# Neighbour-gather network, one core: the 65 leftover points stacked, unit 2's low parts by an adding DMA, and the squared norms' row in float32r

## The chip, the cores and the metric

One core of one Trainium2 chip runs the kernel, of the eight that the chip has. The metric is the time of one execution on the device in microseconds (us), the median of three runs for the kernel before. The engines are called as in the profile: PE is TensorE (PEld its weight loads), DVE is VectorE, ACT is ScalarE, POOL is GpSimd, SP is SyncE.

## The reference

There are 4 batches. `ctx_4096` (4 x 1601 x 512) holds 512 points of 1601 coordinates each, `x` (4 x 256 x 512) the features of these points, and `fside` four 256 x 256 weights. The same computation runs twice, the second time on the result of the first:

```python
sq = jnp.sum(xyz * xyz, axis=1)
d2 = sq[:, :, None] + sq[:, None, :] - 2.0 * jnp.einsum('bdn,bdm->bnm', xyz, xyz)
_, idx = jax.lax.top_k(-d2, k)                       # k = 8 nearest points
for i in range(NUM_BLOCKS):                          # 4 blocks
    p = _lrelu(points)
    g = _group_point(p, idx_t)
    c = jnp.einsum('oi,bin->bon', w_center[i], p)
    gn = jnp.einsum('oi,bikn->bokn', w_neighbor[i], g)
    points = (c + gn.sum(axis=2)) / (K + 1.0) + points
```

Both weights are the same array, so one layer is a product with the weight, followed by a product with a 0/1 matrix that marks each point and its 8 neighbours (`adj`).

## The kernel before

**Phase 1, the neighbours.** For each batch b the Gram matrix of the 512 points is summed over 1601 coordinates. These come as six units k = 0 to 5 of 256 coordinates (two tiles of 128 rows) and a unit 6 of 65 rows (1601 = 12 x 128 + 65), called the rest. Float32r products keep fewer bits than float32, so each unit is split into a high part (`g_high`, written by ACT), a low part (`g_low`) and a combination of both (`g_mixed`, by DVE). PE sums high by high and low by low into the main banks (`main_products`, L326) and mixed by mixed into the mixed banks (`mixed_products`, L352). Each tile takes four matmuls, one for each block row of the symmetric result (`ROWS`, 256 to 384 columns). The low part comes from DVE (`points_low`, L656), or, for the units in `BY_DMA` = (1, 3, 5) of batches 1 to 3, from an adding DMA: ACT writes minus the scaled high part (L539), and POOL issues a DMA that adds the coordinates to it from memory (L292).

When a batch is summed, ACT copies the main banks (`copy_main`, L542: four copies, which free the banks for the next batch's first products), DVE adds the mixed banks (`gram_rows`, L707) and takes the diagonal (`diagonals`, L716, into `half_diag`). A matmul of ones by `half_diag` spreads the squared norms over all rows (`square_row`, L377, in float32), DVE makes the distances (`distances`, L723), PE turns the lower blocks (`turn_distances`, L388), ACT copies those to their place (`copy_low`, L548), DVE finds the eight nearest (`neighbours`, L731), ACT turns the found places to marks (`neighbour_marks`, L557), DVE adds the points themselves (`add_selves`), SP transposes by DMA (L251), and ACT copies the result to `adj` (`copy_adj`, L565). All of this runs for batch b-1 while PE sums batch b.

**Phase 2, the layers.** 32 steps (8 layers x 4 batches, in an interleaved list `STEPS`): ACT makes the leaky ReLU and its high part (`relu_parts`), POOL the low part (`relu_low`), DVE the mixed one; PE multiplies with the weight (`y_main`, L400, and `y_mixed`, L423), ACT and DVE split the result (`y_high`, `y_remainder`, `y_low`), PE multiplies with `adj` (`out_step`, L437), DVE updates the state. Step 0 begins inside batch 3 of phase 1.

**What sets the order.** Every engine runs its own list, written out by hand, strictly in order, and waits on semaphores. A waiting instruction holds up all behind it in that engine's list. A batch's first matmuls wait for `copy_main` of the batch before:

```python
FREED = (2, 2, 3, 4)
if b > 0 and k == 0 and t == 0:
    pe.wait_ge(main_copied, (b - 1) * NB + FREED[n])
```

so the fourth of them waits for the fourth copy. On ACT, `copy_main(b)` stands at the end of this list for batch b (L613 to L631): the parts of units 5 and 6 of batch b, `copy_low(b-1)`, `copy_adj(b-2)` (in batch 1 the four scaled weights `w_low`, L622), then the parts of units 0 to 3 of batch b+1 with the marks between. SP loads a unit of the next batch as soon as the products and the mixed part of the same unit are done (`load_unit`, L231).

## Time and profile before

| what | value |
|---|---|
| median of 3 runs | 322.07 us (321.73 to 323.11) |
| the profiled execution's own time | 321.73 us |
| its span in the profile | 319.9 us |
| PE busy | 314.8 us (98%) |
| DVE busy | 251.7 us (79%) |
| ACT busy | 172.6 us (54%) |
| POOL busy | 94.0 us (29%) |
| granted PE clock | 1.00 of full speed throughout |

The span is what the profile shows from the first to the last instruction. The execution's own time is 1.8 us longer; what lies around the span belongs to no instruction. PE works in phase 1 up to about 108 us, in phase 2 after it. Batches 1, 2 and 3 begin on PE at 29.88, 54.39 and 78.91 us, and the first product with `adj` at 110.62 us. An engine's busy share is an average; what counts for the end is which instruction PE waits for.

### The profile page before, as it was taken

To read this page: it belongs to the slowest core of one execution; us is meant where nothing else is said; L and a number is where in the kernel's file an instruction comes from. 1 tells how busy PE (TensorE), PEld (TensorE's weight loads), DVE (VectorE), ACT (ScalarE), POOL (GpSimd) and SP (SyncE) were. 2 spreads that over 40 slices of the span, in tenths; PEclk is the share of its full clock that TensorE was granted. 3 is DMA by queue.
4 is the path that set the end of the run, shared out by engine and by line. 5 is a ranking of instruction groups with operands and counts; after the bars stand their busy time and mean duration, and the time that the engine had idled before them with its cause. 6 is when DMAs were issued, how large, how long until landed. Compare 5 with 4: busy or idle time off the path is not lost.

```text
span 319.9 us, 5033 instructions
## 1 busy us (share of the span) xinstructions
PE 314.8 (98%) x1974; PEld 287.5 (90%) x1974; DVE 251.7 (79%) x333; ACT 172.6 (54%) x255; POOL 94.0 (29%) x85
## 2 busy tenths in 40 slices
PE   8999999999999899999999999999999999999996
PEld 6999999999999688898888988888888988889885
DVE  3995799899899969998777767777776767767674
ACT  4557387388377346546584455444554455544530
POOL 2011111101126304433344333443344333443330
PEclk9999999999999999999999999999999999999999
DMA  7979959988950300000300000000000000000113
GB/s 251 315 284 198 267 166 223 237 283 190 261 92 1 66 2 0 2 0 2 66 1 2 1 3 0 0 0 2 0 2 0 2 0 0 2 0 2 67 67 134
DMA packets 17313, 25.52 MB, mean 80 GB/s; under 512 B 9476, under 2 KB 10756, under 8 KB 17288
## 3 DMA queue, kind: packets, MB, share of 16 engines
q1 hardware_dynamic: 15992, 20.46, 21.3%
q0 software_dynamic: 1296, 4.72, 8.2%
q8 instruction: 16, 0.26, 0.3%
q14 instruction: 9, 0.07, 0.1%
HBM read 20.98 MB, written 2.10 MB: 72 GB/s over the span
## 4 chain that ended last, share of the span: by engine, by line
PE 96%; DVE 2%; DMA 1%; issue 0%; ACT 0%; DVEq 0%
PE wide L444 38%; PE wide L323 29%; PE wide L417 18%; PE wide L433 9%; DMA raw<-in_ctx_dram 1%; PE wide L385 1%; PE wide L392 1%; PE wide L373 1%; DVE gram L713 0%; DVE y_lo L757 0%; DVE r_mixed L690 0%; PE wide L396 0%; DVE half_diag L720 0%; ACT g_high L527 0%; DVE state L765 0%
## 5 line engine op out<-in xcount | busy, mean ns | idle before, releaser
L301 POOL TENSOR_TENSOR r_low<-relu,r_high 128x512 fp32r<-128x512 f32 x64 | 83.7, 1331 | 135.7 <-ACT r_high L593 135.7
L444 PE MATMUL wide<-adj,y_hi 128*128 128x512 f32 (+1 forms) x260 | 101.8, 393 | 1.2 <-DVE y_lo L757 1.2
L444 PE MATMUL wide<-adj,y_lo 128*128 128x512 f32 (+1 forms) x260 | 101.7, 393 | 0.0
L598 ACT CAST y_hi<-wide 128x1024 fp32r<-128x1024 f32 x32 | 32.6, 1018 | 89.2 <-PE wide L417 89.2
L750 DVE TENSOR_TENSOR y_rest<-wide,y_hi 128x1024 f32<-128x1024 f32 x32 | 39.1, 1223 | 30.3 <-ACT y_hi L598 30.2
L765 DVE SCALAR_TENSOR_TENSOR state<-wide,state 128x512 f32<-128x512 f32 (+1 forms) x65 | 44.1, 678 | 20.0 <-PE wide L444 19.9
L444 PEld LDWEIGHTS wide<-adj,y_hi 128*128 128x128 f32 x260 | 49.0, 188 | 10.7 <-issue 2.0
L444 PEld LDWEIGHTS wide<-adj,y_lo 128*128 128x128 f32 x260 | 48.9, 188 | 8.7
L593 ACT ACTIVATE r_high<-relu 128x512 fp32r<-128x512 f32 x64 | 40.6, 634 | 2.0
L590 ACT ACTIVATE relu<-state 128x512 f32<-128x512 f32 x64 | 40.2, 627 | 1.5 <-POOL r_low L301 1.5
L757 DVE SCALAR_TENSOR_TENSOR y_lo<-wide,y_rest 128x1024 fp32r<-128x1024 f32 x32 | 39.1, 1222 | 0.0
L690 DVE SCALAR_TENSOR_TENSOR r_mixed<-r_low,r_high 128x1024 fp32r<-128x1024 f32 x32 | 38.9, 1216 | 0.2 <-POOL r_low L301 0.2
L433 PEld LDWEIGHTS wide<-w_mixed,r_mixed 128*128 128x128 f32 x256 | 34.5, 188 | 2.9
L417 PEld LDWEIGHTS wide<-w_high,r_high 128*128 128x128 f32 x256 | 34.6, 188 | 2.6
L417 PE MATMUL wide<-w_low,r_low 128*128 128x256 f32 x256 | 35.5, 281 | 0.0
L417 PE MATMUL wide<-w_high,r_high 128*128 128x256 f32 x256 | 35.4, 280 | 0.0
L433 PE MATMUL wide<-w_mixed,r_mixed 128*128 128x256 f32 x256 | 35.3, 280 | 0.0
L323 PE MATMUL wide<-g_high 128*128 128x256 f32 x192 | 34.4, 322 | 0.3 <-ACT g_high L527 0.3
L530 ACT ACTIVATE g_high<-raw 128x1024 fp32r<-128x1024 f32 x23 | 23.9, 1064 | 17.5 <-DMA raw<-in_ctx_dram 17.5
L417 PEld LDWEIGHTS wide<-w_low,r_low 128*128 128x128 f32 x256 | 32.4, 188 | 0.2 <-POOL r_low L301 0.2
L323 PE MATMUL wide<-g_low 128*128 128x256 f32 x192 | 32.2, 310 | 0.0
L323 PE MATMUL wide<-g_mixed 128*128 128x256 f32 x192 | 31.5, 310 | 0.0
(57 smaller groups left out, 285.7 us busy)
## 6 DMA issues: line engine op xcount, KB each, us to landing
raw<-in_ctx_dram SPq DMA_DIRECT2D x23, 512.0 KB, 5.5
g_low<-in_ctx_dram POOLq DMA_DIRECT2D x9, 512.0 KB, 7.9
state<-in_x_dram SPq DMA_DIRECT2D x4, 512.0 KB, 8.9
out_dram<-state SPq DMA_DIRECT2D x3, 512.0 KB, 2.8
w_raw<-in_fside_BxSxS_dram SPq DMA_DIRECT2D x1, 1024.0 KB, 7.8
rest_raw<-in_ctx_dram SPq DMA_DIRECT2D x4, 130.0 KB
raw<-in_ctx_dram SPq DMA_DIRECT2D x2, 256.0 KB, 3.2
turned<-nbr SPq DMA_TRANSPOSE x16, 3.1
```

The source lines that it names most:

```text
L301: nc.gpsimd.tensor_tensor(r_low[:, n % 3, h, :], relu[:, h, :], r_high[:, n % 3, h, :].bitcast(fp32), ALU.subtract).then_inc(r_low_ready, 1)
L323: return nc.tensor.matmul(sums_of(i, first), part[t][:, i * P:(i + 1) * P], row_of(i, part[t]), start=(start and i < NB - 1), stop=(stop a ...
L417: mm = nc.tensor.matmul(wide[main_at(s)][:, q * C:(q + 1) * C], part[:, s % 3, h, q * P:(q + 1) * P], weights[:, w, h, :], start=(part is ...
L433: mm = nc.tensor.matmul(dst, r_mixed[:, s % 3, h, q * P:(q + 1) * P], w_mixed[:, w, h, :], start=(h == 0), stop=(h == CH - 1))
L444: mm = nc.tensor.matmul(bank[to][:, cols], part[:, s % 2, q, h * P:(h + 1) * P], adj[:, b, q, cols], start=(q == 0 and part is y_hi), stop ...
L590: nc.scalar.activation(relu[:, h, :], state[:, b, h, :], ACT.Prelu, alpha=SLOPE)\
L593: nc.scalar.mul(r_high[:, n % 3, h, :], relu[:, h, :], LEAN).then_inc(r_high_ready, 1)
L598: nc.scalar.copy(y_hi[:, s % 2, :, :], wide[main_at(s)][:, :].rearrange("p (q o) -> p q o", q=NB))\
L690: nc.vector.scalar_tensor_tensor(r_mixed[:, n % 3, :, :], r_low[:, n % 3, :, :].bitcast(fp32), -SHIFT, r_high[:, n % 3, :, :].bitcast(fp32 ...
L750: nc.vector.tensor_tensor(y_rest[:, :, :], wide[main_at(s)][:, :].rearrange("p (q o) -> p q o", q=NB), y_hi[:, s % 2, :, :].bitcast(fp32), ...
L757: nc.vector.scalar_tensor_tensor(y_lo[:, s % 2, :, :], wide[MIXED][:, :].rearrange("p (q o) -> p q o", q=NB), UNMIX, y_rest[:, :, :], op0= ...
L765: nc.vector.scalar_tensor_tensor(state[:, b, h, cols], bank[at][:, cols], SHARE, state[:, b, h, cols], op0=ALU.mult, op1=ALU.add).then_inc ...
```

## The change

1. **The rest is stacked** (all batches). In place of four matmuls on the 65 high rows and four on the 65 low rows, POOL copies 64 high rows and 64 low rows by two DMAs into one tile `rest_both` of 128 rows, for four matmuls. The 65th row's high and low go by two small DMAs into rows 65 to 68 of `rest_left`, the mixed rows by one more into its rows 0 to 64, and ACT scales rows 64 to 68 into `rest_mixed` (`last_rows`); the four mixed matmuls of the rest then take 69 rows.
2. **Unit 2 joins `BY_DMA`**: in batches 1 to 3 ACT writes minus its high part, POOL issues the adding DMA, DVE's `points_low(b, 2)` is gone.
3. **Square rows of batches 0 to 2 in float32r**: ACT copies `half_diag` to a float32r tile (`diagonal_high`), POOL subtracts (`diagonal_low`), PE multiplies twice. They stand after `main_products(b, 2)` instead of before it, and `turn_distances` after `main_products(b, 3)` instead of before it. The square row of batch 3 is as before.
4. **Orders**: on ACT `copy_adj` moves back, behind unit 0 of the next batch (in batch 3 behind `relu_parts(0)`; in step 1 of phase 2 it comes ahead of `copy_low(3)`); in batch 0 weights 0 and 1 come ahead of batch 1's parts; on DVE the distances, the rest and the neighbours change places, two weights' mixed parts come early, and `y_low(0)` comes ahead of `relu_mixed(1)`.

PE in batch 1, between the square row and the turning of the distances (`half_diag` the halved diagonal, `dist` the distances, `ident` a unit matrix), before:

```order
L385 MATMUL wide<-half_diag,ones 128x512 [waits diag_ready,w_rest_ready,w_high_ready]
L323 MATMUL wide<-g_high 128x256 [waits g_high_ready_2]
...
L323 MATMUL wide<-g_low 128x256 [waits g_low_ready_2]
...
L323 MATMUL wide<-g_mixed 128x256 [waits g_mixed_ready_1]
...
L392 MATMUL wide<-ident,dist 128x128 [waits dist_ready]
```

and of the kernel after:

```order
L443 MATMUL wide<-diag_high,ones_r 128x512 [waits ones_r_ready,diag_high_ready,w_rest_ready,w_high_ready]
L445 MATMUL wide<-diag_low,ones_r 128x512 [waits diag_low_ready]
L373 MATMUL wide<-g_mixed 128x256 [waits g_mixed_ready_1]
...
L373 MATMUL wide<-g_high 128x256 [waits g_high_ready_3]
...
L373 MATMUL wide<-g_low 128x256 [waits low_landed_3]
...
L457 MATMUL wide<-ident,dist 128x128 [waits dist_ready]
```

The 16 main matmuls of unit 2 now stand ahead of the square row, and those of unit 3 ahead of the turning: both moved back by one unit of the list.

ACT in batch 2, from the copies of turned distances to the copies of the Gram rows (`copy_main`), before:

```order
L555 COPY dist<-wide 128x256
L568 CAST adj<-turned 128x1024 x2
L530 ACTIVATE g_high<-raw 128x1024 x2
L539 ACTIVATE g_low<-raw 128x1024
L562 ACTIVATE nbr<-marked 128x1024
L530 ACTIVATE g_high<-raw 128x1024 x2
L539 ACTIVATE g_low<-raw 128x1024
L546 COPY gram<-wide 128x256
```

and of the kernel after:

```order
L640 COPY dist<-wide 128x256
L596 ACTIVATE g_high<-raw 128x1024
L653 CAST adj<-turned 128x1024 x2
L596 ACTIVATE g_high<-raw 128x1024
L616 ACTIVATE g_low<-raw 128x1024
L647 ACTIVATE nbr<-marked 128x1024
L596 ACTIVATE g_high<-raw 128x1024
L616 ACTIVATE g_low<-raw 128x1024
L624 ACTIVATE rest_mixed<-rest_left,factors 5x512
L596 ACTIVATE g_high<-raw 128x1024
L616 ACTIVATE g_low<-raw 128x1024
L631 COPY gram<-wide 128x256
```

Between the same two places there is one more low part and the small scaling of `rest_mixed`.

POOL after its constants (batch 0's copies, then batch 1), in the kernel after; before, this stretch held only the DMAs of `g_low`:

```order
L331 DMA rest_both<-rest_parts 64x512
L333 DMA rest_both<-rest_parts 64x512
L337 DMA rest_left<-rest_parts 2x1x512 x2
L339 DMA rest_left<-rest_mixed 65x512
L314 DMA g_low<-in_ctx_dram 128x1024 x3
L322 TENSOR_TENSOR diag_low<-half_diag,diag_high 128x512
L314 DMA g_low<-in_ctx_dram 128x1024
```

Five DMAs and one subtraction were added to each batch's list.

The diff, cut to its core:

```diff
-    BY_DMA = (1, 3, 5)
+    BY_DMA = (1, 2, 3, 5)
...
+            def diagonal_low(b):
+                pool.wait_ge(diag_high_ready, b + 1)
+                if b > 0:
+                    pool.wait_ge(sq_row_ready, b)
+                nc.gpsimd.tensor_tensor(diag_low[:, :], half_diag[:, :], diag_high[:, :].bitcast(fp32), ALU.subtract)\
+                    .then_inc(diag_low_ready, 1)
+            def rest_copies(b):
+                if b > 0:
+                    pool.wait_ge(main_summed, b * NB)
+                pool.wait_ge(g_high_ready[PAIRS], b + 1)
+                pool.dma_start(rest_both[0:HALF, :], rest_high[0:HALF, :]).then_inc(rest_both_landed, 16)
+                pool.wait_ge(g_low_ready[PAIRS], b + 1)
+                pool.dma_start(rest_both[HALF:P, :], rest_low[0:HALF, :]).then_inc(rest_both_landed, 16)
+                if b > 0:
+                    pool.wait_ge(mixed_summed, b * NB)
+                for first in (REST, REST + 2):
+                    pool.dma_start(rest_left[first:first + 2, :], rest_parts[HALF:REST, :, :]).then_inc(last_rows_landed, 16)
+                pool.wait_ge(g_mixed_ready[PAIRS], b + 1)
+                pool.dma_start(rest_left[0:REST, :], rest_mixed[0:REST, :]).then_inc(rest_left_landed, 16)
             def relu_low(n):
...
+            rest_copies(0)
             for b in range(1, B):
                 for k in BY_DMA:
+                    if k == 5:
+                        diagonal_low(b - 1)
                     points_low(b, k)
+                rest_copies(b)
             for n in range(B * LAYERS):
                 relu_low(n)
...
+                if k == PAIRS:
+                    pe.wait_ge(rest_both_landed, 32 * (b + 1))
+                    for i in ROWS:
+                        product(i, [rest_both], 0, MAIN_BANK, start=False, stop=True).then_inc(main_summed, 1)
+                    return
                 high, low = tiles_of(k, g_high, rest_high), tiles_of(k, g_low, rest_low)
                 for t in range(len(high)):
...
+                    pe.wait_ge(rest_scaled, b + 1)
+                    for i in ROWS:
+                        nc.tensor.matmul(sums_of(i, MIXED_BANK), rest_left[0:LEFT, i * P:(i + 1) * P],
+                                         row_of(i, rest_mixed[0:LEFT, :]), start=False, stop=(i != ROWS[0]))\
+                            .then_inc(mixed_summed, 1)
+                    return
                 mixed = tiles_of(k, g_mixed, rest_mixed)
                 pe.wait_ge(g_mixed_ready[k], b + 1)
...
-                pe.wait_ge(diag_ready, b * NB + NB)
-                nc.tensor.matmul(bank[SQ_BANK][:, :], ones[:, :], half_diag[:, :], start=True, stop=True)\
-                    .then_inc(sq_row_ready, 1)
+                    pe.wait_ge(ones_r_ready, 1)
+                if b < B - 1:
+                    pe.wait_ge(diag_high_ready, b + 1)
+                    nc.tensor.matmul(bank[SQ_BANK][:, :], ones_r[:, :], diag_high[:, :], start=True, stop=False)
+                    pe.wait_ge(diag_low_ready, b + 1)
+                    nc.tensor.matmul(bank[SQ_BANK][:, :], ones_r[:, :], diag_low[:, :], start=False, stop=True)\
+                        .then_inc(sq_row_ready, 1)
+                else:
+                    pe.wait_ge(diag_ready, b * NB + NB)
+                    nc.tensor.matmul(bank[SQ_BANK][:, :], ones[:, :], half_diag[:, :], start=True, stop=True)\
+                        .then_inc(sq_row_ready, 1)
             def turn_distances(b):
...
                 else:
                     main_products(b, 1)
                     mixed_products(b, 0)
+                main_products(b, 2)
+                if b > 0:
                     square_row(b - 1)
-                main_products(b, 2)
                 mixed_products(b, 1)
+                main_products(b, 3)
                 if b > 0:
                     turn_distances(b - 1)
-                main_products(b, 3)
                 mixed_products(b, 2)
                 if b == 0:
...
+            def diagonal_high(b):
+                if b > 0:
+                    act.wait_ge(sq_row_ready, b)
+                    act.wait_ge(diag_low_ready, b)
+                act.wait_ge(diag_ready, b * NB + NB)
+                nc.scalar.copy(diag_high[:, :], half_diag[:, :]).then_inc(diag_high_ready, 1)
             def points_parts(b, k):
                 points_high(b, k)
+                if b > 0 and k == 5:
+                    diagonal_high(b - 1)
                 if by_dma(b, k):
                     act.wait_ge(g_high_ready[k], parts_up_to(b, k))
                     nc.scalar.mul(unit(k, g_low, rest_low), unit(k, raw, rest_raw), -LEAN)\
                         .then_inc(minus_high_ready[k], 1)
+            def last_rows(b):
+                act.wait_ge(factors_set, 3)
+                act.wait_ge(last_rows_landed, 32 * (b + 1))
+                act.wait_ge(rest_left_landed, 16 * (b + 1))
+                nc.scalar.mul(rest_mixed[HALF:LEFT, :], rest_left[HALF:LEFT, :], factors[HALF:LEFT, 0:1])\
+                    .then_inc(rest_scaled, 1)
             def copy_main(b):
...
+            act.wait_ge(consts_ready, 1)
+            nc.scalar.copy(ones_r[:, :], ones[:, :]).then_inc(ones_r_ready, 1)
             for k in range(UNITS):
                 points_high(0, k)
+            weights_high(0)
+            weights_high(1)
             points_parts(1, 0)
             points_parts(1, 1)
-            weights_high(0)
-            weights_high(1)
             points_parts(1, 2)
             points_parts(1, 3)
+            last_rows(0)
             weights_high(2)
             weights_high(3)
...
                 points_parts(b, 5)
                 points_parts(b, 6)
                 copy_low(b - 1)
-                if b >= 2:
-                    copy_adj(b - 2)
                 if b == 1:
                     for l in range(BLOCKS):
                         act.wait_ge(w_rest_ready, l + 1)
                         nc.scalar.mul(w_low[:, l, :, :], w_raw[:, l, :, :], SHIFT).then_inc(w_ready, 1)
                 if b < B - 1:
                     points_parts(b + 1, 0)
+                    if b >= 2:
+                        copy_adj(b - 2)
                     points_parts(b + 1, 1)
                     neighbour_marks(b - 1, 0)
                     points_parts(b + 1, 2)
+                    last_rows(b)
                     points_parts(b + 1, 3)
                     copy_main(b)
                     neighbour_marks(b - 1, 1)
                     points_parts(b + 1, 4)
                 else:
                     relu_parts(0)
+                    copy_adj(b - 2)
                     neighbour_marks(b - 1, 0)
                     relu_parts(1)
+                    last_rows(b)
                     copy_main(b)
                     neighbour_marks(b - 1, 1)
...
                 points_mixed(b, 1)
                 points_low(b, 2)
-                distances(b - 1)
                 points_mixed(b, 2)
-                points_low(b, 3)
                 points_low(b, 4)
                 points_mixed(b, 3)
-                points_low(b, 5)
-                neighbours(b - 1, 0)
-                neighbours(b - 1, 1)
+                distances(b - 1)
                 points_low(b, 6)
                 points_mixed(b, 6)
                 points_mixed(b, 4)
+                neighbours(b - 1, 0)
+                neighbours(b - 1, 1)
                 neighbours(b - 1, 2)
                 neighbours(b - 1, 3)
                 points_mixed(b, 5)
                 if b < B - 1:
                     points_low(b + 1, 0)
                     points_mixed(b + 1, 0)
-                    weights_mixed(2 * b - 2)
-                    weights_mixed(2 * b - 1)
+                    if b == 1:
+                        for l in range(2, BLOCKS):
+                            weights_mixed(l)
                 else:
                     relu_mixed(0)
             add_selves(B - 2)
             y_remainder(0)
             gram_rows(B - 1)
             diagonals(B - 1)
+            y_low(0)
             relu_mixed(1)
-            y_low(0)
             for s in range(1, B * LAYERS):
                 y_remainder(s)
                 if s == 1:
```

## Rows read from the trace of the kernel before

**Rows 1.** Page: busy time by engine (share of the span), instructions.
```profile
PE 314.8 (98%) x1974; PEld 287.5 (90%) x1974; DVE 251.7 (79%) x333; ACT 172.6 (54%) x255; POOL 94.0 (29%) x85
```

**Rows 2.** Timeline of PE, batch 2: start us, us, line, operation, count.
```profile
54.39 1.33 PE L323 MATMUL wide<-g_high 128*128 128x256 f32 x8
...
60.28 1.02 PE L385 MATMUL wide<-half_diag,ones 128*128 128x512 f32 x2
...
62.32 1.34 PE L323 MATMUL wide<-g_low 128*128 128x256 f32 x8
...
75.36 0.75 PE L323 MATMUL wide<-rest_low 65*128 65x256 f32 x4
75.94 2.53 PE L323 MATMUL wide<-g_mixed 128*128 128x256 f32 x16
...
78.91 1.33 PE L323 MATMUL wide<-g_high 128*128 128x256 f32 x8
```

**Rows 3.** Timeline of ACT, batch 2; idle time before a row in brackets.
```profile
65.31 0.27 ACT L551 COPY dist<-wide 128x128 f32<-128x128 f32 x1 [5.97 <-PE wide L392]
...
66.16 2.03 ACT L568 CAST adj<-turned 128x1024 fp32r<-128x1024 bf16 x2
68.06 2.04 ACT L530 ACTIVATE g_high<-raw 128x1024 fp32r<-128x1024 f32 x2
70.13 1.06 ACT L539 ACTIVATE g_low<-raw 128x1024 fp32r<-128x1024 f32 x1
71.09 1.04 ACT L562 ACTIVATE nbr<-marked 128x1024 bf16<-128x1024 f32 x1
...
74.07 1.06 ACT L539 ACTIVATE g_low<-raw 128x1024 fp32r<-128x1024 f32 x1
75.79 1.42 ACT L546 COPY gram<-wide 128x256 f32<-128x256 f32 x4 [0.67 <-PE wide L323]
77.07 1.09 ACT L562 ACTIVATE nbr<-marked 128x1024 bf16<-128x1024 f32 x1
```

**Rows 4.** Timeline of ACT, batch 0.
```profile
26.27 1.06 ACT L573 ACTIVATE w_high<-wide 128x512 fp32r<-128x512 f32 x2
27.22 1.41 ACT L546 COPY gram<-wide 128x256 f32<-128x256 f32 x4
```

**Rows 5.** Timeline of DVE, batch 0: the last mixed part.
```profile
20.34 0.69 DVE L681 SCALAR_TENSOR_TENSOR rest_mixed<-rest_low,rest_high 65x512 fp32r<-65x512 f32 x1
```

**Rows 6.** Timeline of PE: batch 0 to 1, and the first adjacency product.
```profile
25.68 0.83 PE L323 MATMUL wide<-rest_high 65*128 65x256 f32 x4
...
29.88 1.33 PE L323 MATMUL wide<-g_high 128*128 128x256 f32 x8
...
110.62 0.47 PE L444 MATMUL wide<-adj,y_hi 128*128 128x512 f32 x1 [1.18 <-DVE y_lo L757]
```

**Rows 7.** Timeline of ACT, batch 3.
```profile
84.45 1.06 ACT L530 ACTIVATE g_high<-raw 128x1024 fp32r<-128x1024 f32 x1 [4.49 <-DMA raw<-in_ctx_dram]
...
92.57 0.66 ACT L590 ACTIVATE relu<-state 128x512 f32<-128x512 f32 x1
...
102.54 1.04 ACT L598 CAST y_hi<-wide 128x1024 fp32r<-128x1024 f32 x1
```

**Rows 8.** Timeline of DVE, batch 3.
```profile
105.21 1.69 DVE L713 SCALAR_TENSOR_TENSOR gram<-wide,gram 128x256 f32<-128x256 f32 x4 [0.18 <-PE wide L323]
...
108.12 1.22 DVE L690 SCALAR_TENSOR_TENSOR r_mixed<-r_low,r_high 128x1024 fp32r<-128x1024 f32 x1
109.26 1.21 DVE L757 SCALAR_TENSOR_TENSOR y_lo<-wide,y_rest 128x1024 fp32r<-128x1024 f32 x1
```

**Rows 9.** Page: one kind of DMA, KB each, median us to landing.
```profile
g_low<-in_ctx_dram POOLq DMA_DIRECT2D x9, 512.0 KB, 7.9
```

**Rows 10.** Timeline of POOL, batch 3.
```profile
94.05 5.84 POOL L301 TENSOR_TENSOR r_low<-relu,r_high 128x512 fp32r<-128x512 f32 x3 [6.29 <-ACT r_high L593]
```

**Rows 11.** Page: the time of the DMA engines by kind, one row.
```profile
q0 software_dynamic: 1296, 4.72, 8.2%
```

53 lines of the change are left out of this document (38 added, 15 removed).

## The prediction

> **What bounds the kernel now.** I read the busy times first: PE works 98% of the span [rows 1], so what PE doesn't do is saved, and what PE waits for is lost. The waits come next: behind its start-up PE waits once, 1.18 us ahead of the first product with `adj`, for `y_lo` [rows 6]. Then PE's timeline of one batch: batch 2 runs from 54.39 to 78.91 with no wait, 24.52 us [rows 2]. ACT is the engine to look at beside it, since PE's next batch waits for `copy_main`. ACT starts `copy_low` at 65.31, works without a pause to 75.1, waits 0.67, and starts `copy_main` at 75.79 [rows 3]. So there are two loops round a batch: PE's own work, and PE to the turned distances, to ACT's list, to `copy_main`, to PE. The reader is to see which of the two is longer, and by how much.
>
> The second, before: with T the start of a batch on PE, `copy_low` starts at T + 10.92 (65.31 - 54.39). From there to where ACT is ready for `copy_main` it takes 9.72 us (74.07 + 0.96 - 65.31, the 0.96 being the step from a low part to the next, 70.13 to 71.09) [rows 2, 3]. The fourth copy ends 1.42 after the first starts, and PE needs it only for its fourth matmul, 0.44 after the batch's start (three matmuls of 0.148: the twenty from 75.94 to 78.91 take 2.97). I add 0.06 for the signal. So the next batch can start 1.04 after `copy_main`. Sum: 10.92 + 9.72 + 1.04 = 21.68 us, against PE's 24.52. ACT has 2.84 us of slack.
>
> **The change, part by part.**
>
> PE's work. The four `rest_low` matmuls go, 0.58 us (75.36 to 75.94), in each of four batches. The time of a matmul goes by its columns, 128 rows or 65 (0.148 in both, same rows), so the stacked four cost what the four high ones did, and 69 rows for 65 cost nothing. The square row costs 2.04 (60.28 to 62.32) less the 1.18 of the eight `g_high` matmuls in that stretch: 0.86. In its place stand two float32r matmuls of 512 columns. None of that shape is in these rows; by columns they take 2 x 512 / 320 (the mean of the 256 and 384 columns) x 0.148 = 0.47. The bounds: nothing saved at all (0.86), or all saved but one matmul (0.24). I take 0.47, thus 0.39 less in batches 1 to 3 [rows 2]. PE's own loop is 24.52 - 0.58 - 0.39 = 23.55 us. If PE stayed the bound, that gives 0.58 x 4 + 0.39 x 3 = 3.5 us.
>
> ACT's loop. The turning moves behind the 16 matmuls of unit 3, and unit 2's 16 move ahead of the square row without changing what lies before the turning: 2.36 later, 0.39 back, so `copy_low` starts at T + 12.89. Inside ACT's list one low part is added. High and low of one unit wait for each other (1.09 from high to low where two highs are 0.98 apart: 68.06, 70.13), so it costs 0.96 and 0.15 more, 1.11. `last_rows` on 5 rows of 512: the bounds are 0.25 (a copy of 128 columns, 0.27 busy) and 1.0 (1024 columns); a scaling of 512 columns takes some 0.6 [rows 3, 7], so 0.55. The list is 9.72 + 1.66 = 11.38 us long. The order of `copy_adj` within it changes nothing. The loop is 12.89 + 11.38 + 1.04 = 25.3 us [rows 2, 3]. That is longer than PE's 23.55: **PE waits about 1.75 us at the start of batches 2 and 3, for `copy_main`**, and a batch takes 0.8 us more than before. What hid ACT's list, 2.84 us of slack, is used up by 1.97 + 1.66, and PE comes 0.97 sooner. Batch 1, with the scaled weights in place of `copy_adj`, I take as the same.
>
> Batch 0. PE: 29.88 - 0.58 = 29.3 for batch 1 [rows 6]. ACT: `copy_main(0)` started at 27.22 directly behind the pair of weights (0.95) [rows 4]. The added low part and `last_rows(0)` push it by 1.66, and moving weights 0 and 1 ahead of batch 1's parts fills a part of a wait for data; it gives back between 0 and 0.95. I take 28.4, the middle, so batch 1 starts at 29.4: 0.45 sooner.
>
> DVE, POOL and the DMAs. DVE loses 1.22 x 3 us of low parts and waits for the square row; PE never waited for it in phase 1, so nothing of that is saved there. The diagonal's chain (ACT 0.6, POOL's subtraction 1.3 to 1.95) has from T + 4 to T + 8.25, where PE wants the square row: hidden. POOL's subtraction is like `r_low`, of which three took 5.84, 1.95 each [rows 10]. The Trainium skill ("SBUF — State Buffer", section Who interferes with whom) says that GpSimd and a DVE operation with two SBUF inputs shut each other out for a whole instruction; by it DVE would lose up to 1.3 us a batch to `diag_low`, which DVE, having lost 1.2 of low part, can bear. The five new DMAs of a batch are wanted late: `rest_both` at T + 19.9, and `rest_left` at T + 21.6, with `rest_mixed` made at about T + 12. In batch 0 it is close: `rest_mixed` is ready at 21.03 [rows 5], three issues of about 0.9 stand ahead of the last, so it goes at 23.0, and ACT wants it at 26.85. The landing is not shown for 130 KB; at the most it is the 7.9 of a 512 KB adding DMA [rows 9], 4.0 us late, at the least none. I take a quarter of 7.9 and some traffic, 3 us: in time. By the Trainium skill ("DMA: Bandwidth & Descriptors", section Anatomy of one DMA), 2.0 us and the bytes at 436 GB/s, it would be 2.3 us; the same rule gives 3.2 for a low DMA where the row has 7.9.
>
> Batch 3. It starts at 29.4 + 25.3 x 2 = 80.0, 1.1 later than before. ACT's list there: `copy_low` at 92.9, 0.85; `relu_parts(0)` 2.4 (four of 0.6); `copy_adj` 1.9; marks 0.95; `relu_parts(1)` 2.4; `last_rows` 0.55; `copy_main` 1.28; marks 0.96; so `y_hi(0)` starts at 104.2 (before 102.54) and ends at 105.25 [rows 3, 7]. Behind it DVE does `y_rest` 1.2, `gram_rows` and `diagonals` 2.91 (105.21 to 108.12), then `y_lo(0)` 1.2, which no longer stands behind `relu_mixed(1)` (1.14 gained), and PE starts 0.15 after: 110.7 [rows 6, 8]. PE's own work would be done by then: 80.0 + 27.2 for `y_main(1)`. Before it was 110.62. So 1.1 lost and 1.0 won back.
>
> Phase 2 behind it is unchanged. Sum: +0.1 us, that is 321.8 by the profiled execution's own 321.73, which lies 0.34 under the median of 322.07; against the median **322.2 us**.
>
> **The rivals.**
> - *ACT's list is covered after all* (PE bound throughout). For it: PE is at 98%, and each term of the ACT loop is a difference of some tenths. Against it: it takes 1.75 us less of a list of 11.4 whose instructions stand in the rows. Then batches 1, 2 and the start of 3 save 0.97 each with 0.45 of batch 0, and batch 3 ends 1.0 nearer: -3.9, 318.2 us. Half way, with 0.8 us of wait a batch, 320.2.
> - *A late transfer becomes the new wait* (slower). `diagonal_high` stands on ACT behind unit 5's high part, which waits for its data. In batch 3 that came at 84.45 [rows 7]; PE wants the square row at 80.0 + 8.25 = 88.3, and high part, diagonal, subtraction take 3.1 to 3.7. So it decides from an arrival after 84.6 on. The queue of POOL's DMAs took 8.2% of 319.9 us for nine, 2.9 us of all 16 engines each [rows 11]; one more ahead of that load makes it land at up to 87.3, 2.7 us late, and every such us goes through the turning, ACT's list and `y_hi` to the end. With that, 322.2 + 2.0 = 324.2. The load is issued some 1 us sooner than before, since DVE ends `g_mixed` of unit 5 sooner, which speaks against. The same cost comes if `rest_left(0)` lands late (up to +4.0).
> - *The change of work on DVE does nothing, and PE's saving is eaten exactly*: that is the forecast.
>
> **How the numbers follow.** A difference under 0.5% (1.6 us) can't be told from no change in this kernel. The forecast, ACT's loop near 25.3: 0.5, all within 0.5%. ACT covered, wholly or mostly: 0.26, of which 0.24 are below 320.5. A late transfer: 0.24, of which 0.21 are above 323.7. The few left over in both are within. So faster 0.24, same 0.55, slower 0.21. The range reaches to half of each rival, from 318.9 to 324.3.
>
> **What the profile after would show.** Right: PE waits ahead of the first matmuls of batches 2 and 3, released by ACT's `gram` copy, 1 to 2 us each; batch starts at about 29.4, 54.7 and 80.0; ACT has no wait ahead of `copy_main` in batches 1 and 2; `rest_both` takes four matmuls in 0.59; two square matmuls in 0.47; first `adj` product at 110.7. Wrong: a PE wait ahead of the square row or the turned distances, an ACT wait ahead of `last_rows`, or no PE wait at a batch's start.

## The result: slower by 1.2%, and what the profile after shows

The kernel after takes 327.22 us (median of 6 runs, 324.22 to 329.40), the kernel before 321.95 beside it (6 runs, 321.63 to 323.11). Two of the six runs of the kernel after count as slow (over 1.5% above its fastest), and the ratio, from the fast runs alone, is 1.0116, with an interval of 1.0088 to 1.0144. The forecast was 322.2 us and no difference, with a range up to 324.3: it was wrong. The profiled execution took 328.6 us with a span of 325.7, 5.8 above the span of before.

The page of the kernel after: busy time by engine, the granted clock in 40 slices of 8.1 us, two kinds of DMA queue, and the landings (as [rows 1, 9, 11]).

```profile
PE 313.4 (96%) x1958; PEld 285.8 (88%) x1958; DVE 247.6 (76%) x333; ACT 180.3 (55%) x266; POOL 110.3 (34%) x111
PEclk9999999799689999999999999999999999999999
q1 hardware_dynamic: 15992, 20.46, 21.4%
q0 software_dynamic: 3008, 7.91, 13.8%
g_low<-in_ctx_dram POOLq DMA_DIRECT2D x12, 512.0 KB, 9.1
rest_both<-rest_parts POOLq DMA_DIRECT2D x8, 128.0 KB, 7.0
rest_left<-rest_mixed POOLq DMA_DIRECT2D x4, 130.0 KB, 4.6
```

PE is busy for 1.4 us less and still ends later. The clock line has three low slices where before it had none. POOL's queue carries 7.91 MB for 4.72: a batch has five DMAs more there for the rest and, in batches 1 to 3, unit 2's as a sixth. An adding DMA lands after 9.1 us for 7.9. PE's timeline shows where the time went (idle time before a row, and its releaser, in brackets):

```profile
30.78 1.71 PE L373 MATMUL wide<-g_high 128*128 128x256 f32 x8 [0.83 <-ACT gram L631]
32.33 1.35 PE L373 MATMUL wide<-g_low 128*128 128x256 f32 x8
...
39.45 0.40 PE L443 MATMUL wide<-diag_high,ones_r 128*128 128x512 f32 x1
39.69 0.40 PE L445 MATMUL wide<-diag_low,ones_r 128*128 128x512 f32 x1
39.92 1.35 PE L373 MATMUL wide<-g_mixed 128*128 128x256 f32 x8
...
56.76 2.43 PE L373 MATMUL wide<-g_high 128*128 128x256 f32 x8 [1.84 <-ACT gram L631]
58.98 2.03 PE L373 MATMUL wide<-g_low 128*128 128x256 f32 x8
60.85 1.35 PE L373 MATMUL wide<-g_high 128*128 128x256 f32 x8
...
83.12 0.85 PE L409 MATMUL wide<-rest_mixed,rest_left 69*128 69x256 f32 x4 [1.47 <-ACT rest_mixed L624]
85.92 2.48 PE L373 MATMUL wide<-g_high 128*128 128x256 f32 x8 [1.95 <-ACT gram L631]
88.19 2.33 PE L373 MATMUL wide<-g_low 128*128 128x256 f32 x8
90.32 1.75 PE L373 MATMUL wide<-g_high 128*128 128x256 f32 x8
91.92 1.34 PE L373 MATMUL wide<-g_low 128*128 128x256 f32 x8
...
116.45 1.19 PE L498 MATMUL wide<-w_mixed,r_mixed 128*128 128x256 f32 x8 [0.61 <-DVE gram L804]
118.75 1.10 PE L450 MATMUL wide<-half_diag,ones 128*128 128x512 f32 x2 [1.11 <-DVE half_diag L813]
119.89 0.47 PE L509 MATMUL wide<-adj,y_hi 128*128 128x512 f32 x1
```

The waits of the forecast are there: 1.84 and 1.95 us at the starts of batches 2 and 3, released by the `gram` copy. What it did not have is beside them. The eight `g_low` matmuls that take 1.19 us from row to row behind batch 1's start (32.33 to 33.52) take 1.87 and 2.13 in batches 2 and 3. The windows say why (stretch, its length and PE's busy time, granted clock, DMA share, GB/s):

```profile
56.76:58.98 2.22, 2.22 (x8) 0.58 0.99 270
58.98:60.85 1.87, 1.87 (x9) 0.59 1.05 232
60.85:85.92 25.07, 21.65 (x146) 0.97 1.10 248
83.97:85.92 1.95, 0.00 (x1) 0.61 1.05 235
85.92:88.19 2.27, 2.27 (x8) 0.50 1.06 249
88.19:90.32 2.13, 2.13 (x9) 0.50 1.07 248
```

0.50 is the lower of the clock's two levels, 1.2 for 2.4 GHz. At batch 3 the clock had fallen already inside the wait (0.61 from 83.97 to 85.92, where PE did nothing), and PE had stood idle for 1.47 us shortly ahead of it. From 56.76 to 60.85 PE does in 4.09 us what takes 2.37 at full clock (32.33 to 34.70), and from 85.92 to 91.92 in 6.00 what takes 3.55: 4.2 us.

The first product with `adj` begins at 119.89 against 110.62 [rows 6], 9.3 us late. Of this, PE's waits from batch 0 on are 7.8 for 1.2 before, so 6.6; the clock is 4.2; the saved matmuls are -3.5, as predicted; 2.0 are left in small pieces (0.65 in batch 0 ahead of its last wait, 0.4 and 0.3 in groups right behind waits, the rest not traced). But from there to the end the kernel after needs 205.8 us (325.7 - 119.89), that before 209.3 (319.9 - 110.62): 3.5 come back in a phase where no instruction differs. Two questions, then: what makes phase 1 late, and what makes phase 2 short.

On the first, here is ACT in batch 2, to be held against [rows 3], and then SP's DMA issues there:

```profile
71.44 0.27 ACT L636 COPY dist<-wide 128x128 f32<-128x128 f32 x1 [8.00 <-PE wide L457]
...
74.35 1.06 ACT L596 ACTIVATE g_high<-raw 128x1024 fp32r<-128x1024 f32 x1 [1.93 <-DMA raw<-in_ctx_dram]
...
82.35 0.71 ACT L624 ACTIVATE rest_mixed<-rest_left,factors 5x512 fp32r<-5x512 f32 x1
...
85.14 1.39 ACT L631 COPY gram<-wide 128x256 f32<-128x256 f32 x4
```

```profile
58.82 6.25 SPq L273 DMA_TRANSPOSE turned<-nbr  x4
65.16 13.93 SPq L263 DMA_DIRECT2D raw<-in_ctx_dram  x6
```

ACT's list holds a wait of 1.93 us that was not there before: for batch 3's first unit. SP issues its load at 65.16, behind the transposes, and it lands 9.2 us later; the same load landed after 6.0 us before. Of the transposes the first goes out 2.06 us after the batch's start (58.82 - 56.76); before it was 1.04 (55.43 - 54.39), since they wait for marks that ACT makes behind its late `copy_main`. So the data come late for two reasons: a late list delays its own loads, and the loads take longer.

### The profile page after: what moved, and what is told of

It is laid out like the page before. It is cut to its first block, busy times and chain, and to the rows that moved or that the text cites. A ratio compares the mean times of both kernels' runs of the same rounds, so it can differ in the third digit from the quotient of the medians.

```text
span 325.7 us, 5053 instructions
## 1 busy us (share of the span) xinstructions
PE 313.4 (96%) x1958; PEld 285.8 (88%) x1958; DVE 247.6 (76%) x333; ACT 180.3 (55%) x266; POOL 110.3 (34%) x111
## 3 DMA queue, kind: packets, MB, share of 16 engines
q0 software_dynamic: 3008, 7.91, 13.8%
## 4 chain that ended last, share of the span: by engine, by line
PE 74%; ACT 12%; DMA 7%; issue 3%; SPq 2%; DVE 1%; DVEq 0%
PE wide L509 37%; PE wide L482 17%; PE wide L373 10%; PE wide L498 9%; DMA raw<-in_ctx_dram 7%; ACT g_high L596 3%; SPq L273 2%; ACT nbr L647 2%; ACT g_low L616 1%; ACT gram L631 1%; ACT adj L653 1%; ACT rest_mixed L624 1%; ACT relu L675 1%; ACT w_low L708 1%; DVE gram L804 0%
## 5 line engine op out<-in xcount | busy, mean ns | idle before, releaser
L347 POOL TENSOR_TENSOR r_low<-relu,r_high 128x512 fp32r<-128x512 f32 x64 | 82.4, 1310 | 128.6 <-ACT r_high L678 128.6
L373 PE MATMUL wide<-g_high 128*128 128x256 f32 x192 | 36.0, 333 | 5.1 <-ACT gram L631 4.6
L373 PEld LDWEIGHTS wide<-g_high 128*128 128x128 f32 x192 | 31.1, 205 | 6.8 <-issue 5.5
L482 PEld LDWEIGHTS wide<-w_high,r_high 128*128 128x128 f32 x256 | 33.9, 188 | 2.6
L498 PE MATMUL wide<-w_mixed,r_mixed 128*128 128x256 f32 x256 | 34.5, 277 | 0.6 <-DVE gram L804 0.6
L482 PE MATMUL wide<-w_high,r_high 128*128 128x256 f32 x256 | 34.5, 277 | 0.0
L482 PE MATMUL wide<-w_low,r_low 128*128 128x256 f32 x256 | 34.3, 276 | 0.0
L373 PE MATMUL wide<-g_low 128*128 128x256 f32 x192 | 33.9, 321 | 0.0
L772 DVE SCALAR_TENSOR_TENSOR g_mixed<-g_low,g_high 128x1024 fp32r<-128x1024 f32 x24 | 30.1, 1254 | 4.7 <-DMA g_low<-in_ctx_dram 4.3
```

Source lines behind the costliest of these rows:

```text
L347: nc.gpsimd.tensor_tensor(r_low[:, n % 3, h, :], relu[:, h, :], r_high[:, n % 3, h, :].bitcast(fp32), ALU.subtract).then_inc(r_low_ready, 1)
L373: return nc.tensor.matmul(sums_of(i, first), part[t][:, i * P:(i + 1) * P], row_of(i, part[t]), start=(start and i < NB - 1), stop=(stop a ...
L482: mm = nc.tensor.matmul(wide[main_at(s)][:, q * C:(q + 1) * C], part[:, s % 3, h, q * P:(q + 1) * P], weights[:, w, h, :], start=(part is ...
L498: mm = nc.tensor.matmul(dst, r_mixed[:, s % 3, h, q * P:(q + 1) * P], w_mixed[:, w, h, :], start=(h == 0), stop=(h == CH - 1))
```

## The experiments

All ratios are to the kernel before, run in turn with it on the same chip. Each profile is of one execution.

**1. The wait alone, and the wait filled.** `x2_wait_alone` is the kernel before with seven needless copies on ACT ahead of `copy_main` of batches 1 and 2:

```diff
+                    for n in range(7):
...
+                        nc.scalar.copy(spare[:, :, :], w_high[:, 0, :, :].bitcast(fp32)).then_inc(spare_done, 1)
                     copy_main(b)
```

> The kernel before, with seven scalings of nothing on ACT (128x512 copies into a spare tile, each behind the other, 4.6 us) ahead of the copies of the Gram rows in batches 1 and 2, nothing else. ACT's slack there is 2.84 us, so PE should wait 1.8 us at the start of batches 2 and 3. Theory: the wait costs twice, 1.8 us each and the clock's fall behind each (1.0 to 2.3 us in the changed kernel): +5 to +8 us on the span. Rival (a wait costs its own length alone): +3.5 us, and the granted clock stays at 1.00.

327.14 us, ratio 1.0160 (1.013 to 1.019), and a span 5.3 us longer, within the theory's 5 to 8. Its windows behind the two waits, of 1.35 and 1.69 us:

```profile
55.85:58.20 2.35, 2.35 (x14) 1.00 1.04 245
82.57:84.90 2.33, 2.33 (x9) 0.57 1.03 241
84.90:87.20 2.30, 2.30 (x13) 0.69 1.09 386
```

The clock held behind the first, which the theory didn't have, and fell behind the second. 3.0 us of waits moved the first product with `adj` by 5.4 us, to 115.99, with no other edit; 1.7 of it is the low clock (PE needs 4.09 us from 82.57 to 86.66 for what takes 2.37). So two waits at batch starts cost more than the 3.5 us that the change saves on PE. They don't make up the whole loss of the kernel after.

`x1_fill_wait` is the kernel after with 14 bf16 matmuls of ones in that wait, in batches 1 and 2:

```diff
+                if 0 < b < B - 1:
+                    pe.wait_ge(low_copied, b * NB)
+                    for _ in range(14):
+                        nc.tensor.matmul(bank[7][:, 0:2 * P], ones..., ones..., start=True, stop=True)
```

> The changed kernel, with 14 small bf16 matmuls of ones (256 columns, into a free bank) on PE behind the last products of batches 1 and 2, where PE waits for ACT's copies anyway. Theory (ACT's list ends late, PE waits 1.8 to 2.0 us, and the granted clock falls to its lower level afterwards, 0.58 to 0.50 for some 4 us): the waits for the copies stay where they are, at most as long as before less 1.5 us, the granted clock stays 1.00 after them, and the span falls by 3 to 4 us, the clock's part alone, to about 322. Rival (transfers that come late set the time, and the low clock only fills waits that would be there anyway): the batches start where they did, 56.8 and 85.9 us, and the time is the same within 1 us.

327.56 us, ratio 1.0127 (1.0058 to 1.0196): nothing gained over the kernel after in total, where the theory wanted 3 to 4 us. The profile shows that the clock holds, and why the total doesn't fall:

```profile
58.93 1.70 PE L558 MATMUL wide<-ones 128*128 128x256 bf16 x14
60.91 1.70 PE L373 MATMUL wide<-g_high 128*128 128x256 f32 x8 [0.28 <-ACT gram L636]
...
87.77 1.69 PE L373 MATMUL wide<-g_high 128*128 128x256 f32 x8 [0.39 <-ACT gram L636]
```

The clock is 1.00 behind both filled waits (60.91 to 63.30 and 87.77 to 90.20), and batch 2 takes 26.86 us for 29.16; a part of that is ACT's wait for data, 1.05 us for 1.93. But batch 1 began at 33.52 (30.78 in the kernel after), behind waits for `w_raw`, `rest_both` and ACT's `gram`, there the clock fell (0.77 from 33.52 to 36.00), and batch 1 took 27.39 us for 25.98. Up to there the instructions are those of the kernel after, and in two more runs for which that holds (`z1` and `y3` below) batch 1 begins at 32.95 and 33.09. So this start differs between executions by more than 2 us, and in time the filling is not shown to pay.

**2. Which DMAs are to blame.** `x3_no_unit_2` is the kernel after with `BY_DMA = (1, 3, 5)` again; `z6_unit_2_alone` is the kernel before with `BY_DMA = (1, 2, 3, 5)`; `x4_rest_alone` is the kernel before with the stacked rest alone (its functions as in the change, and the rest's parts on DVE ahead of the first two neighbours).

> The changed kernel with BY_DMA = (1, 3, 5) as before: unit 2's low parts by DVE again, all else as changed. Theory: ACT's list is 1.1 us shorter in each batch and the loop 24.2 instead of 25.3 us, against 23.5 of PE: the waits at the starts of batches 2 and 3 fall to about 0.7 us each, too short for the clock to fall much; the span falls by 5 us or more, to 320 or less. Rival (the added DMAs of the rest, not the low part, are what is late): waits stay within 0.5 us of the changed kernel's, span within 2 us of its 325.7.

322.64 us (10 runs), ratio 1.0015 (0.9997 to 1.0033), near the theory and against the rival. ACT's extra low part gone and one adding DMA less, PE waits 0.74 and 1.19 us, the clock stays at 1.00 (windows 56.00 to 59.00 and 81.90 to 86.00), and the first product with `adj` begins at 114.51. This takes away both, the list's 1.1 us and a DMA, and doesn't tell them apart; the next two runs add DMAs where ACT has slack.

> The kernel before with BY_DMA = (1, 2, 3, 5), nothing else. ACT's slack is 2.84 us and it gets 1.1 more, so by the ACT loop alone nothing changes: 319.9 us on the span, ratio 1.000. Theory of late transfers (each adding DMA more lets the loads and the transposes behind it land later): ACT waits for data or for the transposes in batch 2, and the time is 1 to 4 us longer. The stacked rest alone came out at 1.019, so I expect some of this here: +1.5 us.

331.45 us, ratio 1.0284 (1.0228 to 1.0339): 9 us, more than the whole change costs. PE starts batch 3 at 79.51, close to before. Then, first ACT; second SP, in the kernel before and here; third PE:

```profile
101.89 1.99 ACT L568 CAST adj<-turned 128x1024 fp32r<-128x1024 bf16 x2 [10.15 <-DMA turned<-nbr]
```
```profile
79.95 7.34 SPq L251 DMA_TRANSPOSE turned<-nbr  x4
81.56 13.05 SPq L251 DMA_TRANSPOSE turned<-nbr  x4
```
```profile
106.39 2.04 PE L417 MATMUL wide<-w_high,r_high 128*128 128x256 f32 x8 [4.84 <-ACT r_high L593]
```

SP needs 13.05 us to issue four transposes that took it 7.34 before, and they land after 17.4 us in place of 6.7 (medians). ACT stands 10.15 us at `copy_adj`, with the parts of step 0 queued behind it, which PE waits for. The theory of late transfers was right in kind, but it had 1 to 4 us, and in batch 2.

> The kernel before with the stacked rest alone (its copies on POOL, the scaling on ACT, and the rest's parts on DVE ahead of the first two neighbour searches so that the copies are in time); unit 2, the square row and the turned distances are where they were. Theory: ACT has 2.84 us of slack and gets 0.7 more work, PE comes 0.58 sooner, so nothing waits, and each batch saves 0.58 us: -2.3 us, 317.6 us on the span. Rival (the DMAs of the stacked rest are themselves late or hold up others): a wait of PE ahead of the stacked matmuls or of the scaled rows, and -1 us or less.

328.91 us, ratio 1.0190 (1.0134 to 1.0245). Again ACT waits for the transposes, in batch 2:

```profile
73.64 2.00 ACT L611 CAST adj<-turned 128x1024 fp32r<-128x1024 bf16 x2 [4.75 <-DMA turned<-nbr]
...
77.37 1.06 ACT L565 ACTIVATE g_high<-raw 128x1024 fp32r<-128x1024 f32 x1 [0.77 <-DMA raw<-in_ctx_dram]
```

The transposes of batch 2 land after 10.4 us here, 5.3 before. In batch 0, ACT gets batch 1's first data at 22.43 (19.04 before), and batch 1 begins at 32.67 for 29.88. My gain of 2.3 us was wrong, and the rival right: PE waits 0.35 us for `rest_both` and 1.12 for the scaled rows, and then 1.95 at batch 3's start, so there is a loss. So either set of POOL's DMAs, alone in the order of before, goes with late transposes, each in one batch of its profile: unit 2's in batch 3 (6.1 us for 5.3 in batch 2), the rest's in batch 2 (6.0 for 6.7 in batch 3). Together in the change's order they cost less than unit 2 alone, so they don't add.

**3. Whether the place in the list helps.** `w2_unit_2_adj_later` is `z6` with `copy_adj` moved back, in batch 2 behind unit 0's parts and in batch 3 behind `copy_main` (the latter is shown):

```diff
                     relu_parts(1)
                     copy_main(b)
+                    copy_adj(b - 2)
                     neighbour_marks(b - 1, 1)
```

> Before with unit 2's low part by the adding DMA, as in the earlier run that came to 1.0284, and copy_adj moved back as well: in batch 2 behind unit 0's parts, in batch 3 behind copy_main instead of ahead of relu_parts and marks. In the earlier run ACT stood 10.15 us at copy_adj in batch 3 for transposes that landed late, and the first product with adj began at 119.7, 9.1 us later than in before. My theory (late transfers cost what stands behind them in a list that runs in order): with copy_adj behind copy_main the same late landing costs next to nothing, the first product with adj begins between 110.5 and 114, and the ratio is 1.000 to 1.012. Rival (the adding DMA slows all transfers, and ACT then waits for something else, the batch's data or the marks): ACT's waits move but their sum stays, and the ratio stays above 1.018.

The ratio is 1.0173 (1.0096 to 1.0250), 4 runs from 325.70 to 332.53: between my range and the rival's. The first product with `adj` is at 118.77, against my 110.5 to 114, so I was mostly wrong:

```profile
103.30 1.06 ACT L562 ACTIVATE nbr<-marked 128x1024 bf16<-128x1024 f32 x1 [7.72 <-DMA turned<-nbr]
```

The next marks write the tile that the late transposes still read. The wait moved from `copy_adj` to them, 10.15 to 7.72 us. SP again needs 11.92 us for the four transposes, which land after 17.5, so this lateness is no accident of one execution, and a later place in ACT's list doesn't take it away.

**4. Other orders.** `z1_transposes_later` (the kernel after, SP's transposes behind two loads of batch 3) and `z2_turning_sooner` (PE turns the distances ahead of unit 3's main products instead of behind them, and DVE makes them ahead of unit 3's mixed part). PE's part of `z2`:

```diff
-                main_products(b, 3)
+                if b == 0:
+                    main_products(b, 3)
+                mixed_products(b, 2)
                 if b > 0:
                     turn_distances(b - 1)
-                mixed_products(b, 2)
+                    main_products(b, 3)
```

> The changed kernel with one move on SP: the four transposes of batch 0's marks stand behind the loads of units 0 and 1 of batch 3 instead of ahead of them. In the changed kernel unit 0's data for batch 3 are issued at 65.2 us behind the transposes and ACT waits 1.93 us for them in the middle of its list. Theory (two costs: ACT's longer list, and this late transfer, which adds to it): that wait goes, batch 3 starts 2 us sooner after batch 2 (27 us or less instead of 29.2), PE's wait ahead of the scaled rest rows goes too, and the time falls by 2 us or more. Rival (ACT's list alone): batch 3 starts where it did, within 0.5 us.

> The changed kernel with the turned distances one mixed unit behind the square row and ahead of unit 3's 16 matmuls (PE: main 2, square row, mixed 1, mixed 2, turning, main 3), so 1.18 us sooner, and the distances on DVE ahead of the mixed part of unit 3. Theory (the loop PE, turning, ACT's list, copies is what is too long): the waits at the starts of batches 2 and 3 fall by 1.2 us each, to 0.7 or so, the clock stays up, and the time falls by 3 to 5 us, to 322 or so. Rival (late transfers set the time): ACT only waits longer for its data, and the time falls by under 1 us.

`z1`: 1.0232 (1.0176 to 1.0289), a miss. Batch 2 takes 28.66 us for 29.16, as the rival had it. ACT then waits 1.31 us for the transposes instead of the data, and the clock fell at all three batch starts, the first of which lies ahead of the edit. `z2`: 324.89 us, 1.0084 (1.0058 to 1.0111), where 322 was forecast; its interval overlaps that of the kernel after, so a gain is not shown. The waits at the starts of batches 1 and 2 shrink to 0.25 and 0.64, which fits a shorter loop to ACT, but the data of batch 3 is then what ACT waits for, and PE behind it (2.46 us ahead of the scaled rows, 1.94 at batch 3's start):

```profile
71.78 1.06 ACT L598 ACTIVATE g_high<-raw 128x1024 fp32r<-128x1024 f32 x1 [4.09 <-DMA raw<-in_ctx_dram]
```

**5. What is good in the change.** `z5_square_row_and_y` puts the float32r square rows, PE's order as in `z2` and `y_low(0)` ahead of `relu_mixed(1)` on the kernel before, with no DMA added; `w3_square_row_y_adj` moves `copy_adj` back as well; `w1_turning_sooner_no_unit_2` is `z2` with `BY_DMA = (1, 3, 5)`.

> The kernel before with the float32r square rows alone and y_low(0) ahead of relu_mixed(1): no stacked rest, unit 2 by DVE. The square row stands behind unit 2's 16 matmuls, the turning behind the mixed products of unit 2, 0.8 us later than before, which ACT's slack of 2.84 us covers; ACT copies the diagonal ahead of unit 5's high part. Theory: PE saves 0.39 us in each of three batches and 1.1 us of its wait for y_lo: -2.3 us, ratio 0.993. Rival (the subtraction on POOL and the copy on ACT hold up others): no gain or a loss, with a wait of PE ahead of the square row.

> The square row in float32r, PE's order and y_low first, all on the kernel before, which came to 0.9966 of it, and now copy_adj moved back too, behind unit 0's parts in batch 2 and behind relu_parts(0) in batch 3, as in the change. By my theory the transposes land in time when no part of units 2 or 6 goes through POOL's queue, so copy_adj has no wait to lose and its place changes nothing: ratio 0.994 to 0.999. Rival (the transposes are close to late in this kernel too): some 0.5 to 1 us comes off, 0.991 to 0.995.

> The kernel after, with unit 2's low part on DVE again and PE's turning behind unit 2's mixed products instead of behind unit 3's. Each half was tried alone: the low part on DVE gave 1.0015 of before, with PE waits of 0.74 and 1.19 us for the gram copy at the starts of batches 2 and 3; the earlier turning gave 1.0084, with waits of 0.25 and 0.64 at the starts of batches 1 and 2, and 2.46 us at the end of batch 2 behind ACT's 4.09 us for batch 3's data. My theory (the lateness of ACT's list comes from the late turning, and the lateness of the data from the additional adding DMA): both are gone, PE waits under 0.5 us at each start, the granted clock stays at 1.00, and the 1.9 us of the two waits come off: a ratio of 0.990 to 0.997. Rival (the five DMAs of the stacked rest alone keep the transposes and the data of batch 3 late): ACT still waits over 1 us in its list, and the ratio is 1.00 or more.

All three came out a little ahead of the kernel before: 321.20 us and 0.9966 (0.9944 to 0.9989); 321.00 and 0.9962 (0.9940 to 0.9984), so no effect of `copy_adj`'s place shows here; 320.93 and 0.9955 (0.9924 to 0.9987). The 0.993 that I had for `z5` lies below its interval. `w1` hit its range by luck: it starts phase 2 at 111.79, 1.2 us later than before, and its gain is the shorter phase 2 (205.8), which my theory for it didn't have. ACT waits 2.54 us for batch 3's first data, as its rival had it, with no adding DMA for unit 2, so these data come late without that DMA too:

```profile
69.24 1.06 ACT L598 ACTIVATE g_high<-raw 128x1024 fp32r<-128x1024 f32 x1 [2.54 <-DMA raw<-in_ctx_dram]
```

PE then shows

```profile
79.73 1.71 PE L373 MATMUL wide<-g_high 128*128 128x256 f32 x8 [1.95 <-ACT gram L633]
```

a wait as long as the one at 85.92 in the kernel after, with the clock at 1.00 behind it (window 78.00 to 84.00). So the clock falls behind such a wait in some cases and not in all.

**6. Phase 2.** From the first product with `adj` to the end it took 205.8 us in six of the seven kernels with the stacked rest (206.8 in `z1`), and 209.2 to 210.9 in the six without; in `z1`, `w2` and `z6`, which have the 206.8, 210.0 and 210.9, the clock is still low where it begins. Those seven have one tile of 4 bytes a partition (`factors`) in front of `gram`. Tiles are placed at multiples of 32 bytes, so it moves `adj`, a moving operand, from 132384 (32 beyond a multiple of 64) to a multiple of 64, beside the 4 to 9 KB of the other new tiles. (`z5` and `w3` move `adj` by 4608 bytes, which leaves it 32 beyond a multiple of 64, and take 209.3.) `y1_tiles_moved_by_32_bytes` does the small move alone, `y3_after_factors_last` takes it from the kernel after, and `y2_best` is `w3` with it:

```diff
+        spare = sb("spare", [P, 1], fp32)
         nbr = sb("nbr", [P, NB * (N + P)], bf16)
```

> The kernel before, with one unused tile of 4 bytes a partition between top8 and nbr, and no instruction changed. All tiles from nbr on (turned, adj, ident, ones, the weights, state, relu) then lie 32 bytes further: adj moves from 132384 to 132416 and w_high from 175392 to 175424, from an odd to an even multiple of 32. In the traces so far phase 2 (from the first product with adj to the end) takes 205.8 us in six of the seven kernels that have the 4-byte tile of factors ahead of these tiles, and 209.2 to 210.9 in the six that don't, with the weights' products at 277 ns against 280. My theory (the place of adj and the weights, modulo 64 bytes, sets it): phase 2 takes 205.8 us, phase 1 is as before, and the ratio is 0.986 to 0.992. Rival (it comes from the 4 KB by which the stacked rest's tiles move them, or from something else in those kernels): phase 2 stays at 209.3 and the ratio at 0.998 to 1.002.

> The kernel after, with its 4-byte tile of factors behind all other tiles instead of ahead of gram: everything from gram on lies 32 bytes nearer, adj at 141088 instead of 141120. By the theory of the 32 bytes phase 2 takes 209.3 us instead of 205.8, and the ratio to before is 1.018 to 1.028, which is what phase 1 of the change costs without this gain. By the rival (the 4 KB of the stacked rest, or its instructions) phase 2 stays at 205.8 and the ratio at 1.01 to 1.015.

> The same unused tile of 4 bytes in the kernel with the float32r square row, PE's order, y_low first and copy_adj moved back, which came to 0.9962 of before with a span of 319.6 us. By the theory of the 32 bytes its phase 2 goes from 209.3 to 205.8: span 316.1, ratio 0.983 to 0.988. By the rival it stays at 0.996.

An unused tile of 4 bytes, no instruction changed: **319.08 us, ratio 0.9890 (0.9852 to 0.9929)**. PE's rows in phase 2 (start, duration of the group), first of the kernel before, then of `y1`:

```profile
150.08 1.11 PE L417 MATMUL wide<-w_low,r_low 128*128 128x256 f32 x8
151.03 0.39 PE L444 MATMUL wide<-adj,y_hi 128*128 128x512 f32 x1
...
152.91 1.10 PE L433 MATMUL wide<-w_mixed,r_mixed 128*128 128x256 f32 x8
```
```profile
150.01 1.07 PE L418 MATMUL wide<-w_low,r_low 128*128 128x256 f32 x8
150.91 0.39 PE L445 MATMUL wide<-adj,y_hi 128*128 128x512 f32 x1
...
152.78 1.07 PE L434 MATMUL wide<-w_mixed,r_mixed 128*128 128x256 f32 x8
```

Eight matmuls with the weights take 0.95 us from row to row before and 0.90 in `y1`; the eight with `adj` behind them take 1.88 and 1.87. So nearly all of the gain is in the products with the weights.

Phase 2 is 316.9 - 111.03 = 205.9 us. In `y3` it is 330.9 - 121.53 = 209.4, and the ratio is 1.0229 (1.0168 to 1.0290): about what phase 1 of the change costs without the accident. The profile of `y3` is also a second look at the change, since its instructions are those of the kernel after: batches 1 to 3 begin at 33.09, 60.55 and 88.25. ACT waits only 0.35 us for batch 3's first data and PE not at all ahead of the scaled rows of batch 2, yet PE waits 0.89, 1.84 and 1.95 us at the three starts, and the clock is low behind each (0.64, 0.62 and 0.56 over some 3.5 us). `y2` takes 319.37 us, 0.9895 (0.9858 to 0.9932), above its range of 0.983 to 0.988, with a span of 315.3 in the profile. `y1` and `y2` are the best versions; that the edits of `w3` add to `y1` is not shown.

## Why the prediction was wrong, by its own steps

The first product with `adj` was forecast at 110.7 and came at 119.89. The 9.2 us are, rounded, 1.4 in batch 0, 0.7 in batch 1, 3.9 in batch 2 and 3.3 in batch 3. Two steps of the sum failed: the added DMAs were costed at nothing, and the granted clock had no term. In this profile the clock is the larger, 4.2 us against 2.6 that ACT waits for data (1.93 and 0.70).

- **PE's savings** held: `rest_both` takes 0.60 in four matmuls, the two square matmuls 0.47 (39.45 to 39.92), 3.5 us in all.
- **ACT's loop** had the right mechanism: PE waits 1.84 and 1.95 us where 1.75 was forecast, for the releaser forecast, and ACT has no wait ahead of `copy_main`. Batch 1 took 25.98 for 25.3. `last_rows` took 0.71 for 0.55.
- **The first step that failed is the one that costed the added DMAs at nothing** ("The five new DMAs of a batch are wanted late") and unit 2's at one low part of ACT. I asked only whether each lands in time for its own reader, and not what it does to the transfers beside it. Batch 2's loop was to be 25.3 and was 29.16: `copy_low` came at 14.68 for 12.89 (the clock), the list took 13.70 for 11.38 (1.93 of it the wait for batch 3's data), less 0.26 at the end. That wait differs between executions (0.35 in `y3`), so its share is not settled; that DMAs of either kind cost time is shown by `x4` (1.0190) and `z6` (1.0284). The rival "a late transfer" was the right kind, but in another place: not unit 5 of batch 3, not `rest_left(0)`, but the chain from marks to transposes to the first load. For the landing of the rest's copies I used 3 us; the rows show 4.6 and 7.0. The estimate by the Trainium skill ("DMA: Bandwidth & Descriptors", section Anatomy of one DMA), 2.3 us, is not borne out by these rows.
- **The second step that failed is the price of PE's waits, taken at their own length.** The granted clock was no term of the sum, and it cost 4.2 us in the profile: 1.7 in batch 2 and 2.45 in batch 3. Before, PE never waited in a batch, so no row priced a wait otherwise. `x2` prices it: 5.4 us for 3.0 of waits. The Trainium skill ("TensorE: Matmul & The Clock Gate", section What's actually happening) says that the array's clock depends on how busy it has just been; by that rule, beside a wait of 1.75 us a fall was to be asked about. The trace agrees for the two waits of the kernel after, and `w1` shows one of 1.95 without a fall.
- **Batch 0** ended at 30.78 for 29.4, and at 33.09 in `y3`. The two weights that were to fill a wait filled none: ACT got to them only at 19.27, when PE had turned them, and before it had begun unit 0's part at 19.04. Then it waited 0.70 us more for data.
- **Batch 3's end**: the 1.0 us won by `y_low(0)` did not come. The wait for `y_lo` [rows 6] is gone, but two, for `gram` (0.61) and for the last square row's diagonal (1.11), stand in its place. From the batch's start to the first product it was 33.97 for 30.7, 2.45 of it the clock.
- **"Phase 2 behind it is unchanged"** failed too, in the other direction: -3.5 us, from where the tiles lie. Without this luck the miss would have been larger, as `y3` shows.
- **A sum of the rivals**: with ACT covered, 0.45, three times 0.97 and 1.0 add to 4.4 us, where 3.9 is written. Nothing hangs on it here.

## What to carry to other kernels

Moving work from a full engine to DMAs can be paid in the latency of other transfers: look for the chain that has a transfer in it (here marks, transposes, loads, high parts) and price it at a longer landing than the one in your rows. A wait that opens on TensorE in a dense stretch can cost twice its length, since the clock may fall behind it (in `x2` a wait of 1.69 us, and 1.7 us more at the low clock). And when tiles are added or removed, compare the addresses of the moving operands before and after: 32 bytes gave 0.9890 here, the best set of the change's edits without them 0.9962. Profile the same program more than once where you can: the start of batch 1 moved by over 2 us between executions.

## What the runs showed of the hardware

- **Products whose moving operand lies 32 bytes beyond a multiple of 64 are slower here.** Eight float32r matmuls of 256 columns with the weights take 0.95 us from row to row in the kernel before (150.08 to 151.03) and 0.90 in `y1` (150.01 to 150.91); eight of 512 columns with `adj` take 1.88 and 1.87. Over phase 2 the difference is 3.5 us. It was shown by adding the offset and by taking it away. `adj`, the weights and all tiles behind them moved together, so that the weights' own address does it is likely and not shown apart; other offsets were not tried.
- **DMAs added on POOL's queue can make transposes land late.** In batch 3 four transposes landed after 6.7 us in the kernel before, after 17.4 with unit 2's DMA alone and 17.5 with it and `copy_adj` moved; SP took 7.34, 13.05 and 11.92 us to issue them. In batch 2 of the first two it was 5.3 and 6.1. Whether the engines' time or an order among the queues does it stays open; so does why the full change, with more of them, shows 7.4 and an issue of 7.15 in batch 3. The issue time alone also moves with no DMA added: in batch 2, 5.94 before and 7.21 in `x2`.
- **The clock falls behind some short waits on PE and not behind all**: 0.50 after 1.95 us in the kernel after, with 1.47 us of idle time shortly ahead of it, but 1.00 after 1.95 us in `w1` and after 1.35 us in `x2`. It fell to 0.60 behind 0.89 us in `z1`, with 1.08 us idle shortly ahead. What tells them apart is open.
